# Routing of a mixture-of-experts stage: logits taken back by quarters, gate products behind the first expert tile, tokens counted from zero, filler products on TensorE

## What was changed

The transposed logits of each quarter of the tokens go to a PSUM bank of their own, and VectorE copies each quarter out and takes its top 8 and their indices before it waits for the next. Tokens are counted from zero, so that `idx` is one copy out of PSUM and `dest` one step less. GpSimd's first four gathers read `idx` in place, with no copy of the column. The 32 gate products and the read of their result stand behind the first expert tile in the TensorE and VectorE programs, and `gu` moves to another address. TensorE runs 20, 22 and 12 products on the identity, whose result nothing reads, before the ranks, before the slot products, and behind them.

```diff
@@ -213,7 +213,7 @@
         xgTh = at("xgTh", [P, 2, EC, P], 8, F32R)
         xgTl = at("xgTl", [P, 2, EC, P], 12, F32R)
         act = at("act", [P, 2, F], 16)
-        gu = at("gu", [P, 2, F], 19)
+        gu = at("gu", [P, 2, F], 61)
         guTh = at("guTh", [P, 2, FC, P], 22, F32R)
         guTl = at("guTl", [P, 2, FC, P], 25, F32R)
         yo = at("yo", [P, 4, E], 28)
@@ -292,6 +292,7 @@
         block = ctx.enter_context(nc.Block())
 
 
+        LOGITS = (4, 7, 5, 6)
         MISC = (0, 1)
         SB = (2, 3)
         PB = (4, 5)
@@ -509,7 +510,7 @@
 
             rstd(ln1, ve1, rs1, 0)
 
-            pool.iota(tok_i[:, :], pattern=[[P, TILES]], base=1, channel_multiplier=1).then_inc(tables, 1)
+            pool.iota(tok_i[:, :], pattern=[[P, TILES]], base=0, channel_multiplier=1).then_inc(tables, 1)
             pool.iota(iota_ji[:, :], pattern=[[1, SLOT_COLS]], base=0, channel_multiplier=0)\
                 .then_inc(tables, 1)
             pool.iota(iota128[:, :], pattern=[[1, P]], base=0, channel_multiplier=0,
@@ -612,11 +613,10 @@
             pool.wait_ge(x2_stored, 16 * TILES)
             LAG = 6
 
-            def gather(j, r, free):
-                if free:
-                    pool.wait_ge(xT_full, j - 3)
+            def gather(j, r):
+                pool.wait_ge(xT_full, j - 3)
                 pool.tensor_copy(gcol[:, r:r + 1], idx[:, bass.ds(j, 1)]).then_inc(gcol_ready, 1)
-                pool.wait_ge(gcol_ready, j + 1)
+                pool.wait_ge(gcol_ready, j - 3)
                 carry()
                 pool.indirect_dma_start(
                     out=xg[:, r, :], out_offset=None, in_=h3_d[:, :],
@@ -637,18 +637,21 @@
                 ).then_inc(added, 16)
 
             for r in range(4):
-                gather(r, r, False)
+                pool.indirect_dma_start(
+                    out=xg[:, r, :], out_offset=None, in_=h3_d[:, :],
+                    in_offset=bass.IndirectOffsetOnAxis(ap=idx[:, r:r + 1], axis=0),
+                ).then_inc(gathered[r], 16)
             for j in range(4, LAG + 4):
-                gather(j, j % 4, True)
+                gather(j, j % 4)
                 if j >= LAG:
                     scatter(j - LAG, (j - LAG) % 4)
             with pool.Fori(0, (SLOT_TILES - LAG - 4) // 4) as i:
                 for r in range(4):
-                    gather(4 * i + r + LAG + 4, (r + LAG) % 4, True)
+                    gather(4 * i + r + LAG + 4, (r + LAG) % 4)
                     scatter(4 * i + r + 4, r)
             for j in range((SLOT_TILES - LAG) // 4 * 4, SLOT_TILES):
                 if j + LAG < SLOT_TILES:
-                    gather(j + LAG, (j + LAG) % 4, True)
+                    gather(j + LAG, (j + LAG) % 4)
                 scatter(j, j % 4)
 
             for r in range(4):
@@ -1105,13 +1108,16 @@
                 ins.then_inc(route, 1)
                 dve.wait_ge(route, steps)
 
-            dve.wait_ge(logits_full, TILES)
-            step(dve.tensor_copy(logits[:, :, :], ps[:, 4, 0:TILES * NX].rearrange("p (t e) -> p t e", e=NX)))
-            for t in range(TILES):
-                ins = dve.max(top[:, t, :], logits[:, t, :])
-            step(ins)
-            for t in range(TILES):
-                ins = dve.max_index(topi[:, t, :], top[:, t, :], logits[:, t, :])
+            for quarter in range(4):
+                q = range(TILES // 4 * quarter, TILES // 4 * (quarter + 1))
+                dve.wait_ge(logits_full, q.stop)
+                step(dve.tensor_copy(logits[:, q.start:q.stop, :], ps[:, LOGITS[quarter], NX * q.start:NX * q.stop]
+                                     .rearrange("p (t e) -> p t e", e=NX)))
+                for t in q:
+                    ins = dve.max(top[:, t, :], logits[:, t, :])
+                step(ins)
+                for t in q:
+                    ins = dve.max_index(topi[:, t, :], top[:, t, :], logits[:, t, :])
             step(ins)
 
             dve.tensor_tensor(topx[:, :, :], top[:, :, :], top[:, :, 0:1].to_broadcast([P, TILES, 8]),
@@ -1188,18 +1194,15 @@
             dve.tensor_copy(cum_i[:, :], cumt[:, :])
             dve.wait_ge(idx_full, 1)
 
-            step(dve.tensor_scalar(padm[:, :], ps[:, 7, 0:SLOT_COLS], 0.0, None, ALU.is_equal))
-            step(dve.scalar_tensor_tensor(out=destf[:, :], in0=padm[:, :], scalar=tok[:, 0:1],
-                                          in1=ps[:, 7, 0:SLOT_COLS], op0=ALU.mult, op1=ALU.add))
-            dve.tensor_scalar(idx[:, :], destf[:, :], -1.0, None, ALU.add).then_inc(idx_ready, 1)
+            dve.tensor_copy(idx[:, :], ps[:, 7, 0:SLOT_COLS]).then_inc(idx_ready, 1)
 
             step(dve.tensor_copy(token[:, :], ps[:, 7, 0:SLOT_COLS]))
-            dve.tensor_scalar(padm[:, :], token[:, :], float(P), None, ALU.is_le)
+            dve.tensor_scalar(padm[:, :], token[:, :], float(P), None, ALU.is_lt)
             step(dve.scalar_tensor_tensor(out=destf[:, :], in0=token[:, :], scalar=float(P), in1=token[:, :],
-                                          op0=ALU.is_gt, op1=ALU.mult))
+                                          op0=ALU.is_ge, op1=ALU.mult))
             step(dve.scalar_tensor_tensor(out=destf[:, :], in0=padm[:, :], scalar=tok[:, 0:1], in1=destf[:, :],
                                           op0=ALU.mult, op1=ALU.add))
-            step(dve.tensor_scalar(dest[:, :], destf[:, :], -1.0, None, ALU.add))
+            step(dve.tensor_copy(dest[:, :], destf[:, :]))
 
             step(dve.tensor_tensor(gsplit[:, 1, :, :], gate[:, :, :].rearrange("p t k -> p k t"),
                                    gsplit[:, 0, :, :].bitcast(F32), ALU.subtract))
@@ -1211,13 +1214,13 @@
                                       gsplit[:, i, k, :].bitcast(F32).unsqueeze(2)
                                       .to_broadcast([P, TILES, SLOT_COLS]),
                                       ALU.mult).then_inc(hot_g_ready, 1)
-            dve.wait_ge(gates_full, 1)
-            step(dve.tensor_copy(glo[:, :], ps[:, 6, SLOT_COLS:2 * SLOT_COLS]))
-            dve.tensor_tensor(gslot[:, :], ps[:, 6, 0:SLOT_COLS], glo[:, :], ALU.add).then_inc(gates_ready, 1)
-
-            dve.wait_ge(gates_ready, 1)
-            dve.memset(carrier[:, 0:1], 0.0).then_inc(yo_ready, 1)
-
+            def gates_out():
+
+                dve.wait_ge(gates_full, 1)
+                step(dve.tensor_copy(glo[:, :], ps[:, 6, SLOT_COLS:2 * SLOT_COLS]))
+                dve.tensor_tensor(gslot[:, :], ps[:, 6, 0:SLOT_COLS], glo[:, :], ALU.add).then_inc(gates_ready, 1)
+                dve.wait_ge(gates_ready, 1)
+                dve.memset(carrier[:, 0:1], 0.0).then_inc(yo_ready, 1)
 
             def rows_lo(j, r):
                 dve.wait_ge(xT_hi, j + 1)
@@ -1243,6 +1246,8 @@
                     hidden_lo(j - 1, j - 1)
                 gated(j, j, j >= 2)
                 rows_lo(j + 1, (j + 1) % 4)
+                if j == 0:
+                    gates_out()
             with dve.Fori(1, ROUNDS) as i:
                 for r in range(4):
                     hidden_lo(4 * i + r - 1, (r - 1) % 4)
@@ -1479,7 +1484,7 @@
 
                 pe.wait_ge(lgT_ready, q + 1)
                 for t in range(4 * q, 4 * q + 4):
-                    pe.transpose(ps[:, 4, NX * t:NX * t + NX], lgT[:, q % 2, P * (t % 4):P * (t % 4) + P],
+                    pe.transpose(ps[:, LOGITS[q], NX * t:NX * t + NX], lgT[:, q % 2, P * (t % 4):P * (t % 4) + P],
                                  ident[0:NX, 0:NX]).then_inc(logits_full, 1)
 
             for t in range(TILES + 3):
@@ -1494,6 +1499,13 @@
             logits_back(TILES // 4 - 1)
 
 
+            def stay_warm(n):
+
+                for _ in range(n):
+                    pe.matmul(ps[:, 0, 0:P], ident[:, :], ident[:, :], start=True, stop=True)
+
+            pe.wait_ge(x2_ready, TILES)
+            stay_warm(20)
             pe.wait_ge(tables, 13)
             pe.wait_ge(picked_ready, 1)
             for back in range(TILES):
@@ -1502,6 +1514,7 @@
                           start=(back == 0), stop=(back == TILES - 1))
             pe.matmul(ps[:, 6, 0:NX], ones[:, :].bitcast(F32), cnt[:, :], start=True, stop=True).then_inc(ranks_full, 1)
 
+            stay_warm(22)
             for n in range(TOPK * TILES):
                 if n % HOT_TILES == 0:
                     pe.wait_ge(hot_ready, n // HOT_TILES + 1)
@@ -1509,16 +1522,19 @@
                                start=(n == 0), stop=(n == TOPK * TILES - 1))
             mm.then_inc(idx_full, 1)
 
-            for n in range(TOPK * TILES):
-                if n % TILES == 0:
-                    pe.wait_ge(hot_g_ready, 2 * (n // TILES) + 2)
-                mm = pe.matmul(ps[:, 6, 0:2 * SLOT_COLS], hot_p[:, n, :],
-                               hot_g[:, n, :, :].rearrange("p i j -> p (i j)"),
-                               start=(n == 0), stop=(n == TOPK * TILES - 1))
-            mm.then_inc(gates_full, 1)
-
-
+            stay_warm(12)
             pe.wait_ge(idx_ready, 1)
+
```

(12 more changed lines are left out.)

## The computation

```python
def _L0_ffn_ref(x, w_router, w1, w2, w3):     # 8 experts, width 352, top 2
    xf = x.reshape(-1, hidden)
    probs = softmax(xf @ w_router.T)
    scores, idx = top_k(probs, 2)
    scores = scores / sum(scores, -1)
    oh = one_hot(idx, num_experts)
    cw = einsum('tk,tke->te', scores, oh)
    for e in range(num_experts):
        y = silu(xf @ w1[e].T) * (xf @ w3[e].T) @ w2[e].T
        out = out + cw[:, e:e + 1] * y
x = x + attention(layernorm(x))
x = x + mixer(ctx, ctx, layernorm(x))
x = x + _L0_ffn_ref(layernorm(x))
```

## Where the time went without the edit

| what | us |
|---|---|
| median of 3 runs | 1005.17 (1003.66 to 1006.29) |
| the profiled execution | 1002.4 |
| its span | 1000.7 |
| busy in the span: TensorE matmul / VectorE / ScalarE / GpSimd | 874.2 / 616.8 / 351.3 / 337.7 |

### Profiler output for the unedited kernel

The page is one execution under the profiler, slowest core; times in us unless marked ns, Lnnn a source line. Parts: engine busy times, 40 slices in busy tenths (PEclk is TensorE's granted clock), DMA queues, the critical chain, the costliest instruction groups (busy, mean ns, idle before and its releaser), DMA issues.

```text
span 1000.7 us, 17328 instructions
## 1 busy us (share of the span) xinstructions
PE 874.2 (87%) x5242; PEld 707.5 (71%) x5243; DVE 616.8 (62%) x1811; ACT 351.3 (35%) x959; POOL 337.7 (34%) x359
## 2 busy tenths in 40 slices
PE   3989998989999997599888998494799999999993
PEld 3877776777777775466555666364699999998893
DVE  6577867686866867379998889787222222222221
ACT  3364635464545654122222122130133333323331
POOL 5100100000100000477776764220344554464433
PEclk9999989899899987699999999695699999999997
DMA  9000000000000060257788888798768878865544
GB/s 342 12 2 1 2 1 2 0 0 0 0 1 2 2 252 1 89 201 261 280 301 275 283 291 290 289 339 325 273 198 271 262 187 259 280 142 121 114 84 94
DMA packets 44738, 153.39 MB, mean 153 GB/s; under 512 B 5392, under 2 KB 5392, under 8 KB 44048
## 3 DMA queue, kind: packets, MB, share of 16 engines
q1 hardware_dynamic: 30176, 121.57, 33.3%
q0 software_dynamic: 8896, 20.98, 10.8%
q10 hardware_dynamic: 5616, 10.23, 2.8%
HBM read 87.92 MB, written 64.83 MB: 153 GB/s over the span
## 4 chain that ended last, share of the span: by engine, by line
PE 54%; DMA 18%; DVE 12%; issue 9%; POOL 2%; SPq 2%; ACT 2%; DVEq 0%; POOLq 0%; ACTq 0%
PE ps L1274 15%; PE ps L1537 15%; DMA split_weights<-xlo 9%; PE ps L1558 8%; DMA split_down<-dlo 6%; PE ps L1331 4%; PE ps L1344 3%; PE ps L1530 2%; DVE sc L941 2%; PE ps L1284 1%; PE ps L1358 1%; PE ps L1548 1%; ACT sc L714 1%; DVE sc L925 1%; DVE hn L897 1%
## 5 line engine op out<-in xcount | busy, mean ns | idle before, releaser
L1436 PE MATMUL ps<-kv,strip 128*128 128x320 f32 x640 | 183.9, 449 | 20.6 <-DMA strip<-kern_rows 11.3
L1436 PEld LDWEIGHTS ps<-kv,strip 128*128 128x128 f32 x640 | 124.8, 197 | 79.6 <-issue 30.5
L1537 PE MATMUL ps<-whl,xgTh 128*128 x624 | 156.9, 334 | 4.2 <-issue 2.2
L714 ACT ACTIVATE sc<-sc,nm 128x128 f32<-128x128 f32 (+1 forms) x256 | 112.8, 445 | 23.7 <-DVE nm L929 23.4
L1537 PEld LDWEIGHTS ps<-whl,xgTh 128*128 128x128 f32 x624 | 108.2, 191 | 13.9 <-issue 12.4
L1229 DVE TENSOR_TENSOR guTl<-ps,guTh 128x384 fp32r<-128x384 f32 x39 | 21.8, 558 | 143.7 <-ACT guTh L828 143.7
L1537 PE MATMUL ps<-whl,xgTl 128*128 x312 | 101.5, 325 | 0.0
L501 POOL TENSOR_TENSOR rs<-ve,mhalf 128x2 f32<-128x2 f32 x16 | 11.4, 714 | 264.0 <-DVE ve L892 264.0
L1331 PE MATMUL ps<-kT,qT 32*128 32x128 f32 (+1 forms) x512 | 71.2, 368 | 15.9 <-DVE mx L925 15.9
L1558 PE MATMUL ps<-wd,guTh 128*128 (+1 forms) x234 | 82.9, 409 | 1.5 <-DVE guTl L1229 1.5
L560 POOL TENSOR_TENSOR kv<-cx 128x1280 f32 (+1 forms) x32 | 74.3, 2336 | 18.9 <-PE ps L1436 18.3
(11 more groups left out here) (182 smaller groups left out, 1784.9 us busy)
## 6 DMA issues: line engine op xcount, KB each, us to landing
whl<-split_weights SPq DMA_DIRECT2D x32, 704.0 KB, 7.3
wd<-split_down SPq DMA_DIRECT2D x16, 768.0 KB, 11.8
split_weights<-xhi SPq DMA_DIRECT2D x16, 704.0 KB, 6.2
split_weights<-xlo SPq DMA_DIRECT2D x16, 704.0 KB, 7.1
slot_rows<-yo ACTq DMA_DIRECT2D x39, 256.0 KB, 2.9
strip<-kern_rows SPq DMA_DIRECT2D x32, 256.0 KB, 4.8
cx<-ctx_rev SPq DMA_DIRECT2D x1, 6144.0 KB, 18.7
draw<-w_down SPq DMA_DIRECT2D x8, 768.0 KB, 4.3
```

What stands on the lines that cost most here:

```text
L714: ins = act_e.activation(s_t, s_t, ACT.Exp, bias=nm[:, h, t:t + 1], accum_out=sums[:, h, t:t + 1])
L1436: mm = pe.matmul(convolved(r)[:, B * lo:B * lo + B, 0:PAIRS], strip[:, r, P * (lo - m):P * (lo - m) + P], kv[:, r, B * m:B * m + B, :], st ...
L1537: mm = pe.matmul(ps[:, bank_w, 0:F], rows[:, r % 2, c, :], whl[:, bass.ds(e, 1), m, part, F * c:F * c + F].squeeze(1), start=(c == 0 and i ...
```

## Expected

The serial routing chain of VectorE steps and TensorE products was taken as the bound, its savings reaching the end because expert tiles keep TensorE busy to 976 us; 8 - 1.8 + 1.3 = 7.5 us gave 997.7 us, range 994.5 to 1001.8.

## Measured

About level: a run takes 0.49% less time than it did.

| | before | with the change |
|---|---|---|
| median of 20 runs, us | 1003.64 (999.29 to 1008.81) | 998.85 (994.37 to 1002.17) |
| ratio of the times | | 0.9951, 95% interval 0.9936 to 0.9966 |
| the profiled execution / its span, us | 1002.4 / 1000.7 | 997.0 / 995.2 |

A forecast was written before the change was run, and what follows sets the result against it.

The forecast's parts named there:

- Token list earlier by 3.7 us: In the routing, `idx` comes some 3.7 us earlier, at 698.4; first gather issued near 698.8 instead of 702.79.
- the quarters give 2.7 us: Top 8 and indices behind the last logits: three quarters fall into time VectorE waited; about 2.7 us go.
- Slot products warm, to win about 0.5 us: Second half of slot products, 3.61 us at about half clock, ends over 1 us earlier warm; VectorE's tile tables leave 0.5.
- I take 5 us, rows at 703.8: First gather, beside a burst of expert weights lasting to about 704, lands in 5 us, rows at 703.8.
- the 8 us that tile 0 was to come earlier: First expert tile begins about 8 us earlier: rows at 703.8, where before they waited for gate products ending at 711.96.
- Gate products back behind tile 0, less the wait for tile 1's rows, 1.8 us: Behind tile 0, gate products cost 3.5 us at full clock, 7 at half, less some 2 us TensorE waited; 1.8 lost.
- Half of the clock's gain in tile 0, 1.3 us: Tile 0's two groups ran some 6.6 us against about 2 us each at full clock; half the gain counted, 1.3 us.
- 7.5 us: Total gain forecast at the start of tile 1: 8 - 1.8 + 1.3 = 7.5 us; tile 1 begins at about 715.8.
- the 997.7 forecast: Predicted time of the whole changed kernel: 997.7 us, range 994.5 to 1001.8; chance of faster by over 0.3% 0.89.

## Review

### Why the change gained, and less than forecast

Times here are counted from t0, the start of the last transposes of the router's logits. Warm is a granted clock of 1.00 (2.4 GHz), cold one of 0.50 (1.2 GHz). Fillers are the 54 products on the identity; the gate products are the 32 that make the gate of each slot; the burst is the load of the third expert's up and gate weights, four pieces of 704 KB. A tile's rows are the gathered rows that TensorE transposes before it can multiply them.

**Main cause.** Before, the first gathered rows landed at about t0 + 29 (issued at 25.61, landing in 3.6) and waited until the gate products, 7.06 us at half clock, ended at 34.6. Moving the 32 gate products behind the first expert tile is enough to take that wait away and to give the gain of the whole change: alone, put into the kernel before, it brings tile 2's rows from t0 + 50.35 to t0 + 45.77 us, ratio 0.9955 (0.9934 to 0.9977); the whole change gives 45.69 and 0.9951 (0.9936 to 0.9966). It is not the only way: with the gate products left ahead of tile 0 and no fillers, the earlier token list alone (quarters, tokens from zero, gathers without a column copy) brought tile 2's rows to 47.00, ratio 0.9967 (0.9952 to 0.9983), because the gate products then ended at 31.6.

**Why the rest adds next to nothing once the gates are moved.** Quarters, tokens from zero and gathers without a column copy, with the fillers, issue the first gather 4.0 us earlier, at t0 + 21.61; but that is 1.45 us behind the start of the 2.8 MB burst, and it takes 7.3 us instead of 3.6. The landing moves far less than the issue:

| kernel | burst issued, from t0 | first gather issued | its landing took, us | tile 0's rows transposed | tile 2's |
|---|---|---|---|---|---|
| before | 18.55 | 25.61 | 3.6 | 34.56 | 50.35 |
| the whole change | 20.16 | 21.61 | 7.3 | 29.02 | 45.69 |
| the change, logits in one piece | 19.08 | 22.72 | 6.8 | 29.68 | 46.10 |
| the change without fillers | 18.23 | 22.14 | 6.0 | 28.25 | 45.70 |
| before, only the gate products moved | 18.41 | 25.61 | 3.6 | 29.38 | 45.77 |
| the change, burst held back | behind tile 0 | 21.59 | 3.5 | 26.15 | 42.34 |

The pair that differs least in the burst, the change without fillers and the kernel before with only the gate products moved, has the gather issued 3.47 us apart, tile 0's rows 1.13 apart and tile 2's 0.07. With the burst running and the gate products behind tile 0, tile 0's rows are transposed at 28.3 to 29.7, whether the gather is issued at 21.6 or at 25.6; without the burst they are at 26.15 (ratio 0.9908, 0.9877 to 0.9938). The Trainium skill, in "DMA: Bandwidth & Descriptors", section "Queues, rings and completion order", says that each DMA engine goes round the queues it has work for, packet by packet. The trace agrees in that both were under way at once: in the changed kernel the gather's rows were in TensorE at 706.45 us, with the last piece of the burst still under way (it landed at 708.76), and the gather took twice its time on free queues (3.5 us).

Now the forecast's steps.

- Token list earlier by 3.7 us: right, 3.6 (t0 + 21.10 for 24.71), though not by the way I described. I had the quarters give 2.7 us. But the first 20 fillers keep TensorE until t0 + 4.8, while the counts for the ranks are there at t0 + 3.4, and the same fillers let the ranks products run at the full clock, 1.84 us for 15 instead of 3.40. Undoing the quarters moved the gather by 1.1 us only. That the two errors cancelled is luck.
- Slot products warm, to win about 0.5 us: wrong, with little weight. Their second half still took 3.61 us: TensorE waited 1.57 us for VectorE's tables ahead of it, and the granted clock was 0.50 in it. VectorE's tile tables were ready 0.47 us before it ended, so no more than that hung on it.
- **"I take 5 us, rows at 703.8", the step that failed.** The first gather took 7.3 us and the rows were transposed at 706.45. I had named the burst but not worked out what it does to a gather issued 1.45 us behind its start; the same gather took 3.5 us with the burst held back. Of the 8 us that tile 0 was to come earlier, 5.54 came.
- Gate products back behind tile 0, less the wait for tile 1's rows, 1.8 us: right. From tile 1's transposes to tile 1's first product TensorE took 3.93 us instead of 2.16, so 1.77 more.
- Half of the clock's gain in tile 0, 1.3 us: 0.86 came (8.50 us for 9.36 from rows to rows). The fillers stop at 703.7, TensorE idles 2.76 us, and the clock is 0.50 from 708.7 to 713.4.
- Sum: 5.54 - 1.77 + 0.86 = 4.63 us against 7.5; behind tile 2 the gain stays (tile 38's rows come 6.06 us earlier from t0, of which 1.4 come in small steps through the expert tiles; in the kernel without fillers, equal at tile 2, it was 0.5).
- The time itself, 998.85 us, came nearer to the 997.7 forecast than the gain did, and that is luck: the median of 20 runs of the kernel before was 1003.64, 1.5 us under the 1005.17 from which I had subtracted.

**What I had not thought of:** on top of the early token list, the fillers and the move are two ways to the same thing, keeping the gate products out of the way of the rows. With quarters and tokens from zero in all four kernels, tile 2's rows come at

| from t0, us | no fillers | fillers |
|---|---|---|
| gate products ahead of tile 0 | 47.00 | 43.32 |
| gate products behind tile 0 | 45.70 | 45.69 |

Left ahead and cold, the gate products run until 31.6, past the landing at 28.8. Left ahead and warm they take 3.75 us and end at 29.1, half a microsecond past the landing, so putting them behind brings the rows forward by 0.1 us only and costs 1.7 us behind tile 0 and 0.7 of clock: 2.4 us. That kernel, with the gate products ahead and the fillers in, measured 0.9932 (0.9906 to 0.9958). The interval overlaps that of the change; the 2.4 us are shown by the traces, one execution each. So the change is faster than the kernel before, but by the traces it gives up 2.4 us against the fillers and the early token list without the move.

Not tried: the burst held back with the gate products ahead, and fewer fillers before the ranks and behind the slot products. The run with the burst held back kept the move and the fillers in, and its tile 0 also ran warm (6.44 us from rows to rows for 8.50), so its gain at tile 2 is not the landing alone.

### What to carry to other kernels

Before work is moved out of a serial chain, look at what it runs beside: the gate products here could be hidden in a wait of the same length if they ran warm, and then moving them costs. When an earlier issue of a small transfer is the aim, look at what the big queues will be doing at the new time: holding back one early weight load brought tile 2's rows forward by 3.35 us, while issuing the gather 3.5 us earlier into that load, with the gate products already moved, brought 0.07. Count times from a station right before the change: the stages ahead of it ended up to 5.5 us apart in the profiled executions of these kernels.

### What the runs showed of the hardware

- A gather of 128 rows of 2 KB takes 3.2 to 3.8 us to land when it is issued 7 us or more behind the start of the 2.8 MB burst, or with the burst held back. When the first of four is issued 1.5 to 3.9 us behind that start, the slowest of the four takes 6.0 to 7.3 us, in five kernels. Each is one execution.
- The clock does not follow short fillers closely. Twelve of them (24 instructions) ran at a mean of 0.52 over 5.4 us, behind slot products that had run at 0.50 for 3.5 us; it was 1.00 over the 2.7 us in which TensorE then waited for the gather, and 0.50 when tile 0's products came. With the gate products right behind the same fillers, those ran at 1.00.
- The clock can also fall while TensorE is busy. With the burst held back it was 1.00 from 713.5 to 717.4 and 0.60 from 717.4 to 720.0, though TensorE had had no idle time since 709.6 and only 1.61 us before that; tile 1's products took 0.79 us a pair instead of 0.48 there.
- It can stay at half under busy work too: in the kernel before, the 32 gate products ran for 7.06 us without a gap, all at 0.50.
